# Reordering the start of a fused two-layer kernel and spreading late mixing tiles with GpSimd

### What is the reference?

```python
def _L0_cond_ref(x, embedding, W0, b0, W1, b1, W2, b2, weight, bias_k):
    h = gelu(embedding @ W0 + b0); h = gelu(h @ W1 + b1)
    att = softmax(h @ W2 + b2)                                # (128, 8)
    agg_w = einsum('bk,koi->boi', att, weight[..., 0])        # a 32x32 mix per batch
    return einsum('boi,bih->boh', agg_w, x) + (att @ bias_k)[:, :, None]

def _L0_ffn_ref(x, ...):                                      # 4 active experts of rank 8
    y = x @ W_base.T + b_base
    z = einsum('bth,erh->bter', x, A)
    alpha = softmax(log(prior + EPS) + (x @ router_W.T + router_b)[active])
    return y + 2.0 * (z * alpha) @ Bm

def _L1_cond_ref(x, c, weight, c_weight, bias):               # grouped convolution, 9 taps, 4 groups
    return conv(x, weight) + (c @ c_weight.T)[:, :, None] + bias[None, :, None]

def _L1_ffn_ref(x, base_W, gate_W, lora_A, lora_B):           # 28 experts of rank 8, top 2
    return x @ base_W.T + lora(x, softmax(top_2(x @ gate_W.T)))

x = x + _L0_ffn_ref(_L0_cond_ref(x, ...), ...)
x = x + _L1_ffn_ref(_L1_cond_ref(x, ...), ...)
```

### Which lines change?

The order of steps 0 and 1 is rewritten on three engines. The late mixing blocks no longer go from PSUM to `mix` in 16 copies by ACT and DVE: each of the two copies one bank of `p_mix` whole into SBUF (`mix_raw`) before the steps, and POOL spreads it in 16 copies, 8 in step 0 and 8 in step 1. The rounding and stacking of `b0` move behind the softmax of tile 0, `xt` of tile 2 and the mix of tile 1 move before it, and PE makes both halves of u of tile 3 ahead of the g0 transposition of step 1. W1 is split in two halves earlier, and the first `lows_1` moves behind the transposition and low-rank product of step 2.

```diff
 # POOL
+        def raw_blocks(n, b):
+            rows = slice(b * CH, (b + 1) * CH)
+            return (mix[rows, REST, b * CH + n:(b + 1) * CH:BT],
+                    mix_raw[n * CH:(n + 1) * CH, :].rearrange("p (m t b) -> p t b m", b=BT, t=NT)[:, REST, b])
...
                     pool.tensor_copy(g0s[:, 3 * L0N:K0], beta5[:, s.n(), :]).then_inc(g0_beta_done, 1)
+                    if at(s, 0):
+                        pool.wait_ge(raw_act_done, 1)
+                        pool.wait_ge(raw_dve_done, 1)
+                        pool.wait_ge(mix_zeroed, NT // UNROLL)
+                    if at(s, 0) or at(s, 1):
+                        pool.wait_ge(g0_beta_done, s.c + 1)
+                    if at(s, 0) or at(s, 1):
+                        for n in range(2 * s.c, 2 * s.c + 2):
+                            for b in range(BT):
+                                pool.tensor_copy(*raw_blocks(n, b)).then_inc(mix_rest_done, 1)
+                                pool.wait_ge(mix_rest_done, n * BT + b + 1)
 # ACT
+            xt_high(third)
+            mix_high(second)
+            nc.scalar.copy(mix_raw[:, 0:RAW], p_mix[:, 0:RAW]).then_inc(raw_act_done, 1)
             act.wait_ge(rsw0_mm, 1)
             nc.scalar.copy(b0_raw[3 * L0N:3 * L0N + 3], p_rsw0[3 * L0N:3 * L0N + 3]).then_inc(rsw0_done, 1)
-            act.wait_ge(rsw0_done, 1)
...
-            nc.scalar.copy(b0_round[:], b0_raw[:]).then_inc(b0_round_done, 1)
-            xt_high(third)
-            mix_high(second)
...
+                if at(s, 0):
...
+                    nc.scalar.copy(b0_round[:], b0_raw[:]).then_inc(b0_round_done, 1)
...
+                if at(s, 1):
+                    u_high(t, "a")
...
                 if at(s, 0):
+                    xt_high(s + 3)
                     act.wait_ge(mix_zeroed, NT // UNROLL)
-                if early:
-                    mix_copies(REST, [s.c])
                     u_high(t + 1, "b")
-                    mix_high(s + 2)
-                    xt_high(t + 2)
-                    u_high(t + 1, "a")
-                if at(s, 0):
                     act.wait_ge(ld_a1, 16)
                     nc.scalar.copy(a1_hi[:], a1_sb[:]).then_inc(a1_hi_done, 1)
+                    mix_high(s + 2)
+                    u_high(t + 1, "a")
 # DVE
-            V.scalar_tensor_tensor(b0_stack[:], b0_round[:].bitcast(f32), minus_lo_row[0:K0], b0_raw[:],
-                                   ALU.mult, ALU.add).then_inc(b0_done, 1)
+            V.tensor_copy(mix_raw[:, RAW:2 * RAW], p_mix[:, RAW:2 * RAW]).then_inc(raw_dve_done, 1)
             xt_low(third)
+            mix_low(second)
...
-                    u_low(s + 2, "b")
-                    dve.wait_ge(mix_zeroed, NT // UNROLL)
-                    mix_copies(REST, [2])
-                    mix_low(s + 2)
-                    u_low(s + 2, "a")
-                    xt_low(s + 3)
...
-                    mix_low(s + 2)
-                    mix_copies(REST, [3])
-                    u_low(s + 3, "b")
+                    xt_low(s + 3)
                     dve.wait_ge(rs1_mm, 1)
                     V.tensor_copy(rs1[:], p_rs1).then_inc(rs1_done, 1)
+                    u_low(s + 3, "b")
+                    for n in range(2):
+                        half = slice(n * HC // 2, (n + 1) * HC // 2)
+                        dve.wait_ge(w1_hi_done, n + 1)
+                        V.tensor_tensor(w1_lo[:, half], w_sb[:, half], w1_hi[:, half].bitcast(f32),
+                                        ALU.subtract).then_inc(w1_lo_done, 1)
+                        if n == 0:
+                            u_low(s + 3, "a")
...
 # PE
-                    if (s + -LAG).live():
+                    if (s + -LAG).live() and not at(s, 2):
                         lows_1(s + -LAG)
...
                         u_half(t, "b")
+                        if at(s, 1):
+                            u_half(t, "a")
                         transpose_g0(s)
-                        u_half(t, "a")
+                        if at(s, 1):
+                            pe.wait_ge(a1_lo_done, 1)
+                            pe.wait_ge(rsw0_done, 1)
+                            column_sums(p_rs1, P, a1_hi, a1_lo).then_inc(rs1_mm, 1)
+                        else:
+                            u_half(t, "a")
                         low_rank_0(s)
...
                     if at(s, 2):
+                        lows_1(s + -LAG)
```

More of the change, by code:

```diff
@@ L143, in build @@
         mix = sb("mix", [P, NT, P])
+        mix_raw = sb("mix_raw", [P, CH // BT * BATCH])
         ident = sb("ident", [P, P])
@@ L250, in build @@
         mix_mm, mix_act_done, mix_dve_done = sem("mix_mm"), sem("mix_act_done"), sem("mix_dve_done")
+        raw_act_done, raw_dve_done, mix_rest_done = sem("raw_act_done"), sem("raw_dve_done"), sem("mix_rest_done")
         iota_e_done, a0_done, a0_hi_done, a0_lo_done = sem("iota_e_done"), sem("a0_done"), sem("a0_hi_done"), sem("a0_lo_done")
@@ L328, in mix_blocks @@
                     p_mix[n * CH:(n + 1) * CH, :].rearrange("p (m t b) -> p t b m", b=BT, t=NT)[:, tiles, b])
+        RAW = CH // BT * BATCH // 2
+        def raw_blocks(n, b):
+            rows = slice(b * CH, (b + 1) * CH)
+            return (mix[rows, REST, b * CH + n:(b + 1) * CH:BT],
+                    mix_raw[n * CH:(n + 1) * CH, :].rearrange("p (m t b) -> p t b m", b=BT, t=NT)[:, REST, b])
         def by_slot(z):
@@ L335, in build @@
         W0_ORDER = (0, 2, 1, 3)
-        MIX_FIRST, MIX_ALL = BT * BT // 2, BT * BT
+        MIX_FIRST, MIX_REST = BT * BT // 2, BT * BT
         @block.sync
@@ L469, in mix_high @@
                 if t.i is None and t.c in (0, UNROLL):
-                    act.wait_ge(mix_act_done, MIX_FIRST if t.c == 0 else MIX_ALL)
-                    act.wait_ge(mix_dve_done, MIX_FIRST if t.c == 0 else MIX_ALL)
+                    if t.c == 0:
+                        act.wait_ge(mix_act_done, MIX_FIRST)
+                        act.wait_ge(mix_dve_done, MIX_FIRST)
+                    else:
+                        act.wait_ge(mix_rest_done, MIX_REST)
                 after(act, mixed_mm, t, -4)
@@ L512, in _ @@
             mix_high(first)
+            xt_high(third)
+            mix_high(second)
+            nc.scalar.copy(mix_raw[:, 0:RAW], p_mix[:, 0:RAW]).then_inc(raw_act_done, 1)
             act.wait_ge(rsw0_mm, 1)
             nc.scalar.copy(b0_raw[3 * L0N:3 * L0N + 3], p_rsw0[3 * L0N:3 * L0N + 3]).then_inc(rsw0_done, 1)
-            act.wait_ge(rsw0_done, 1)
-            act.wait_ge(ld_rows_b, 16 * ACT0)
-            act.wait_ge(copied_b, 16 * 4)
-            nc.scalar.copy(b0_round[:], b0_raw[:]).then_inc(b0_round_done, 1)
-            xt_high(third)
-            mix_high(second)
             def step(s):
@@ L535, in step @@
                 early = at(s, 0) or at(s, 1)
+                if at(s, 0):
+                    act.wait_ge(rsw0_done, 1)
+                    act.wait_ge(ld_rows_b, 16 * ACT0)
+                    act.wait_ge(copied_b, 16 * 4)
+                    nc.scalar.copy(b0_round[:], b0_raw[:]).then_inc(b0_round_done, 1)
                 if not early and (s + 2).live():
                     mix_high(s + 2)
-                if at(s, 1):
-                    xt_high(s + 3)
-                elif not early and (s + 4).live():
+                if not early and (s + 4).live():
                     xt_high(s + 4)
@@ L551, in step @@
                                          accum_out=t_sum[:]).then_inc(t_exp_done, 1)
-                if t.live():
+                if t.live() and not at(s, 1):
                     u_high(t, "a")
                 if at(s, 0):
+                    xt_high(s + 3)
                     act.wait_ge(mix_zeroed, NT // UNROLL)
-                if early:
-                    mix_copies(REST, [s.c])
                     u_high(t + 1, "b")
-                    mix_high(s + 2)
-                    xt_high(t + 2)
-                    u_high(t + 1, "a")
-                if at(s, 0):
                     act.wait_ge(ld_a1, 16)
                     nc.scalar.copy(a1_hi[:], a1_sb[:]).then_inc(a1_hi_done, 1)
+                    mix_high(s + 2)
+                    u_high(t + 1, "a")
                 if at(s, 1):
+                    xt_high(s + 3)
+                    mix_high(s + 2)
                     act.wait_ge(ld_w1, 16)
-                    nc.scalar.copy(w1_hi[:], w_sb[:]).then_inc(w1_hi_done, 1)
+                    nc.scalar.copy(w1_hi[:, 0:HC // 2], w_sb[:, 0:HC // 2]).then_inc(w1_hi_done, 1)
+                    u_high(t + 1, "b")
+                    nc.scalar.copy(w1_hi[:, HC // 2:HC], w_sb[:, HC // 2:HC]).then_inc(w1_hi_done, 1)
+                    u_high(t + 1, "a")
+                    xt_high(s + 4)
                 if at(s, 2):
@@ L687, in _ @@
             V.tensor_copy(beta5[:, :, 2], beta5[:, :, 0]).then_inc(beta5_done, 1)
-            dve.wait_ge(b0_round_done, 1)
-            dve.wait_ge(lomask_done, 1)
```

(32 more changed lines are left out.)

### Where does the old version spend its time?

How to read it: one execution, slowest core, us unless ns; L and a number is a source line. 1 busy time by engine, 2 the same in 40 slices (tenths; PEclk the granted TensorE clock), 3 DMA queues, 4 the chain that set the end, 5 groups by cost and what they waited for, 6 DMA issues and landing times.

```text
span 402.3 us, 9559 instructions
## 1 busy us (share of the span) xinstructions
PE 382.8 (95%) x3187; PEld 335.7 (83%) x3187; DVE 288.2 (72%) x979; ACT 125.1 (31%) x384; POOL 19.8 (5%) x95
## 2 busy tenths in 40 slices
PE   5977799999999999999999999999999999999976
PEld 4877787888889888888888898888888889877755
DVE  5547688777778777777777887777777778677854
ACT  5335533332233332233222333222332233222310
POOL 5200000000000000000000000000000000000000
PEclk9998879999999999999999999999999999999999
DMA  7756426476777776666677677666666776766651
GB/s 229 230 163 154 94 70 132 122 175 156 181 171 169 183 178 134 164 160 164 150 175 183 156 183 181 155 149 160 160 159 165 179 170 144 159 157 150 142 106 52
DMA packets 70716, 62.97 MB, mean 157 GB/s; under 512 B 3823, under 2 KB 53199, under 8 KB 70570
## 3 DMA queue, kind: packets, MB, share of 16 engines
q1 hardware_dynamic: 70696, 62.74, 64.1%
q10 hardware_dynamic: 2, 0.00, 0.0%
HBM read 45.69 MB, written 16.91 MB: 156 GB/s over the span
## 4 chain that ended last, share of the span: by engine, by line
PE 84%; DVE 7%; DMA 5%; ACT 2%; issue 1%; SPq 1%; DVEq 0%; ACTq 0%
PE p_chy L853 13%; PE p_chy L847 13%; PE p_chy L848 13%; PE p_u L847 9%; PE p_u L853 8%; PE p_u L848 8%; PE p_chy L983 8%; PE p_t L996 3%; DMA win<-x_scratch 3%; PE p_y L847 2%; PE p_y L848 2%; PE p_y L853 2%; DVE mix L623 1%; DMA w_sb<-in_w 1%; DMA x_scratch<-x 1%
## 5 line engine op out<-in xcount | busy, mean ns | idle before, releaser
L847 PE MATMUL p_u<-w_hi,xt_hi 128*128 128x256 f32 (+1 forms) x256 | 72.0, 307 | 2.5 <-DVE w_lo L609 2.5
L848 PE MATMUL p_u<-w_lo,xt_hi 128*128 128x256 f32 (+1 forms) x256 | 69.6, 297 | 0.0
L717 DVE STREAM_TRANSPOSE c<-p_chy 128x512 f32<-128x512 f32 x32 | 22.9, 717 | 56.6 <-PE p_chy L983 56.2
L480 ACT CAST u_hi<-p_u 128x256 fp32r<-128x256 f32 x64 | 24.8, 387 | 107.1 <-PE p_u L853 107.1
L847 PEld LDWEIGHTS p_u<-w_hi,xt_hi 128*128 128x128 f32 x256 | 50.6, 198 | 3.5 <-DVE w_lo L609 1.8
L525 ACT CAST g1t_hi<-p_t 113x256 fp32r<-113x256 f32 x32 | 11.9, 373 | 125.4 <-PE p_t L996 125.4
L848 PEld LDWEIGHTS p_u<-w_lo,xt_hi 128*128 128x128 f32 x256 | 50.7, 198 | 0.0
L847 PE MATMUL p_chy<-w_hi,c_hi 128*128 128x512 f32 x124 | 49.3, 397 | 0.0
L848 PE MATMUL p_chy<-w_lo,c_hi 128*128 128x512 f32 x124 | 48.8, 394 | 0.0
L853 PE MATMUL p_u<-w_hi,xt_lo 128*128 128x256 f32 (+1 forms) x256 | 44.3, 297 | 1.4 <-DVE xt_lo L590 1.4
L983 PEld LDWEIGHTS p_chy<-win,wc_sb 96*32 96x32 f32 x1024 | 26.7, 111 | 17.4 <-issue 12.8
(11 more groups left out here) (165 smaller groups left out, 747.5 us busy)
## 6 DMA issues: line engine op xcount, KB each, us to landing
win<-x_scratch SPq DMA_DIRECT2D x96, 256.0 KB, 4.4
x_scratch<-x SPq DMA_DIRECT2D x32, 260.0 KB, 2.1
xt_sb<-in_xt SPq DMA_DIRECT2D x32, 256.0 KB, 5.3
x_sb<-in_x SPq DMA_DIRECT2D x32, 256.0 KB, 5.3
out<-y_sb SPq DMA_DIRECT2D x32, 256.0 KB, 4.5
w_sb<-in_w SPq DMA_DIRECT2D x4, 256.0 KB, 5.3
w_sb<-in_w SPq DMA_DIRECT2D x1, 1024.0 KB, 7.4
a_sb<-in_a SPq DMA_DIRECT2D x1, 504.0 KB, 3.9
```

The lines of the kernel that those rows point to most:

```text
L480: nc.scalar.copy(u_hi[:, t.mod(4), cols], p_u[:, banks]).then_inc(u_hi_done[half], 1)
L717: V.transpose(c1[:], p_cv).then_inc(c1_tr, 1)
L847: mm(psum, lhs_hi, rhs_hi, start=start and n == 0, stop=False)
L848: mm(psum, lhs_hi, rhs_lo, start=False, stop=False)
```

### How fast was the old version?

| | before |
|---|---|
| median of 3 runs | 404.41 us (402.56 to 407.03) |
| profiled execution | 404.12 us |
| its span | 402.3 us |
| granted TensorE clock, mean | 0.981 |
| PE busy | 382.8 us (95%) |
| DVE busy | 288.2 us (72%) |
| ACT busy | 125.1 us (31%) |
| POOL busy | 19.8 us (5%) |
| the chain that ended last, by engine | PE 84%, DVE 7%, DMA 5%, ACT 2% |

### Did it help?

Change in run time: -1.2%.

The changed kernel takes 400.39 us (median of 20 runs, 396.81 to 404.48); the kernel before took 404.46 us in 20 runs beside them (402.32 to 409.19). The ratio is 0.988, with a 95% interval of 0.9852 to 0.9908: about 4 us faster. The profiled execution took 401.4 us.

A forecast was written before the change was run, and what follows sets the result against it. It took TensorE as busy throughout past 60 us, waiting on other engines between 20 and 50 us. Gains of 5.5 and about 4 us, less 1.5 to 2 us, left 404.4 - 7.5 = 396.9; predicted 397.0 us, between 392.5 and 402.0.

The forecast's parts named there:

- idle time of PE between 20 and 50 us, 7.6 us, is what there is to win, with the lowered clock that follows it: Between 20 and 50 us: 7.6 us of TensorE idle plus 6.8 us of lowered clock, about 14 us to win.
- the net 7.5 us: Between 20 and 50 us: 5.5 us of idle and about 4 us of lowered clock gone, less 1.5 to 2 us.
- both sources that the forecast named: Between 20 and 50 us: some 5.5 of 7.6 us of TensorE idle gone, and about 4 us of lowered clock.
- the new order pays as well, through the earlier logits of tile 0 and the earlier halves of u: Steps 0 and 1: b0's stack and late transfers leave tile 0's softmax; step 1's softmax hides behind a whole u; unsized separately.
- one term of 9.5 us: Between 20 and 50 us: some 5.5 us of idle and about 4 us of lowered clock, copies and new order together.
- splitting W1 in step 1 makes the softmax of tile 2 wait, 1.5 to 2 us: Steps 1 and 2: the softmax of step 2 probably waits for the split of W1, a loss of 1.5 to 2 us.
- POOL's copies take 0.6 to over 1.5 us and may hold ACT: POOL from about 23 us: 16 copies end between 33 and 48 us or later; tile 4's mix is wanted near 43 us.
- The risk: Step 2: at 2 us a copy POOL ends past 55 us and holds ACT, about 406 us; slower by over 1%: 0.07.
- 397.0 us: Whole kernel: predicted time, between 392.5 and 402.0 us; faster by over 1% 0.74, within 1% 0.19, slower 0.07.
- the term for the middle: Between 20 and 50 us: the net gain of about 7.5 us, after the W1 wait is taken off.

### Why was the prediction right, and where it wasn't?

**The main cause.** The kernel is faster because 16 copies of about 0.56 us have left ACT and DVE for POOL. With only that done, in the old order, the kernel took 399.8 and, run again, 399.5 us (ratios 0.9862 and 0.9864 to the kernel before); with only the new order it took 406.1 us (ratio 1.0043, 1.0002 to 1.0084). The whole change gave 0.988. So the spread alone gives all of the gain that these runs can resolve; run side by side, the two kernels' ratios differed by 0.001, with room for about 0.8% either way.

Call step n the time from the first mix product of tile n to that of tile n+1. The gain lies in step 1, which was 17.4 us before, 10.7 us with the spread alone and 10.0 us with the whole change. In the kernel before the copies of both engines stood in one chain there, which ends at DVE's copy `rs` of the column sum, for which PE's convolution waits (lines of the timelines of ACT, DVE and PE):

```profile
43.09 2.28 ACT L486 COPY mix<-p_chy 32x224 f32<-32x224 f32 x4
...
45.66 0.30 ACT L473 CAST mix_hi<-mix 128x128 fp32r<-128x128 f32 x1
46.00 0.29 DVE L598 TENSOR_TENSOR mix_lo<-mix,mix_hi 128x128 fp32r<-128x128 f32 x1 [1.84 <-ACT mix_hi L473]
46.32 2.34 DVE L623 COPY mix<-p_chy 32x224 f32<-32x224 f32 x4
...
49.03 0.41 DVE L774 COPY rs<-p_chy 128x252 f32<-128x252 f32 x1
49.59 1.94 PE L983 MATMUL p_chy<-win,wc_sb 96*32 96x128 f32 x32 [2.74 <-DVE rs L774]
```

Of the 6.7 us by which step 1 became shorter with the spread alone, 2.7 are this wait and 1.4 a wait for `xt_lo`, which stood behind the copies of step 0; both are gone. About 2.5 more are busy time of PE, 12.1 us before and 9.6 us after for the same matmuls, at a granted clock of 0.84 and 1.00. That the wide copies also free the banks of `p_mix` earlier is not the cause: between 9 and 62 us no wait of PE in the kernel before is for the copies of the mix.

**Forecast: idle time of PE between 20 and 50 us, 7.6 us, is what there is to win, with the lowered clock that follows it.** Right on place and mechanism. From the first mix to that of tile 4 the profile has 54.1 us before and 47.5 us after, 6.6 us less, near the net 7.5 us that were forecast. It comes from both sources that the forecast named, in equal parts: PE's idle time in this stretch fell from 7.7 to 4.5 us, and its busy time, for the same work at a higher clock, from 46.3 to 43.1 us. After it the two profiles run alike: 325.5 and 325.4 us to the end.

**Forecast: the new order pays as well, through the earlier logits of tile 0 and the earlier halves of u.** Half right. Against the spread alone, step 0 is 3.7 us shorter (9.1 against 12.8 us) and step 1 0.7 us. But step 2 is 3.8 us longer (16.5 against 12.7 us), so that over four steps only 0.6 us is left (47.5 against 48.1 us), and the measured times don't show even that. The forecast added both parts into one term of 9.5 us and didn't ask what each would be worth without the other.

**Forecast: splitting W1 in step 1 makes the softmax of tile 2 wait, 1.5 to 2 us.** Right in kind and nearly in size, though not in what it is made of. PE waited 2.5 us for g0 of tile 2. Then the clock fell, as these stretches of the changed kernel show (PE busy for all of both; the number after POOL's is the granted clock):

```profile
52.00:54.00 2.00, 2.00 (x12) 2.00 (x11) 0.00 (x0) 0.00 (x0) 0.00 (x0) 0.55 0.00 0
54.00:56.00 2.00, 2.00 (x11) 1.67 (x10) 0.10 (x1) 0.00 (x0) 0.00 (x0) 0.60 0.00 0
```

Taken as lost full-clock time these are 0.9 and 0.8 us. With the low part of W1 made later on DVE, the wait was 1.6 us, the clock stayed at 1.00 and step 2 took 14.0 us. With the wait left at 2.5 us but no fall of the clock, in a kernel that differed only in extra matmuls at the very start, it took 14.8 us. So of the 2.5 us by which step 2 was too long, about 0.9 is the longer wait and 1.6 the clock after it. The forecast had a wait alone. In all, making the low part later shortened the four steps by 2.2 us. The Trainium skill, "TensorE: Matmul & The Clock Gate", section "What's actually happening", says that the gate's window runs freely, so where a kernel meets it differs from run to run; the same wait of 2.5 us in step 2 with a fall of the clock in three profiles and without one in a fourth agrees with that.

**Forecast: POOL's copies take 0.6 to over 1.5 us and may hold ACT.** The risk did not come true: 0.59 us each in the median, all done by 37.6 us, 11 us before ACT asks for the mix of tile 4. But POOL had a price that the forecast left out. While it copies, many of DVE's operations on SBUF operands take longer. These are DVE's in the new order without POOL's copies (start, us, operation):

```profile
24.98 0.23 DVE L756 TENSOR_SCALAR alpha<-z_exp,z_rec 128x4 f32<-128x4 f32 x1
...
25.70 0.19 DVE L765 TENSOR_TENSOR g0s<-g,g0s 128x32 fp32r<-128x32 f32 x1
...
26.47 0.42 DVE L636 TENSOR_TENSOR u_lo<-p_u,u_hi 128x256 fp32r<-128x256 f32 x1
...
34.26 1.21 DVE L780 TENSOR_TENSOR a_lo<-a_sb,a_hi 128x1008 fp32r<-128x1008 f32 x1
```

and the same operations in the changed kernel, while POOL copies:

```profile
28.52 0.56 DVE L766 TENSOR_SCALAR alpha<-z_exp,z_rec 128x4 f32<-128x4 f32 x1
...
29.84 0.58 DVE L775 TENSOR_TENSOR g0s<-g,g0s 128x32 fp32r<-128x32 f32 x1
...
31.00 0.41 DVE L645 TENSOR_TENSOR u_lo<-p_u,u_hi 128x256 fp32r<-128x256 f32 x1
...
34.84 0.41 DVE L645 TENSOR_TENSOR u_lo<-p_u,u_hi 128x256 fp32r<-128x256 f32 x1
35.55 1.55 DVE L788 TENSOR_TENSOR a_lo<-a_sb,a_hi 128x1008 fp32r<-128x1008 f32 x1 [0.30 <-ACT a_hi L585]
```

`alpha`, `g0s` and `a_lo` grew by 0.33 to 0.39 us, and one copy of POOL took 1.46 us against the median of 0.59. `u_lo`, with one operand in PSUM, did not change, though the one at 34.84 us lies in the middle of POOL's copies. Not every operation is hit: `g`, between `alpha` and `g0s`, took 0.19 us in both kernels. The Trainium skill, "SBUF — State Buffer", section "SBUF: two separate sides", says that DVE and GpSimd share one pair of ports, and that a DVE operation with two SBUF inputs and a GpSimd one that reads SBUF exclude each other: whichever starts first holds the pair for its whole instruction. By that rule, the trace agrees for `g0s`, `a_lo` and `u_lo`. The section counts `tensor_scalar`, which `alpha` is, among the operations that can take the pair as well when their operands meet the conditions of a faster mode; whether `alpha` did, no run here shows.

In the gates of tile 0 this lengthens a chain that PE waits for. With the spread alone, in the old order, it is the whole price: the stack of b0, `g` and the two operations on `g0s` took 0.32, 0.31, 0.39 and 0.39 us more than in the kernel before, 1.4 us together, and step 0 is 1.4 us longer. The new order takes the stack of b0 out of this chain.

**Forecast: 397.0 us.** That is a gain of 7.4 us, and the medians have 4.1 us. The measured 400.4 us is 3.4 us above the forecast, though the term for the middle was off by only 0.9 us. Of the 6.6 us won in the four steps some 2.5 us are lost again elsewhere, by estimate from the medians. What the sum took as fixed isn't: the stretch ahead of the first mix, whose PE work the change doesn't touch, took 22.7 us in the one profile of the kernel before, and 26.5 and 25.9 us in the two of the changed one. At 8 us the changed kernel was 0.6 and 0.1 us behind. The other 3.1 us are in both profiles the speed of PE: equal products were slow up to about 18.5 us in the kernel before and up to 27 or 28 us in the changed one. Why is open. It doesn't come with the change each time. With only later work altered the opening took 23.2 us in another profile. And five of the changed kernel's 20 runs had spans of 394.7 to 395.6 us; less the 47.5 us of the four steps and the 325.4 us behind them, this leaves some 22 to 23 us for the opening, by estimate. But three of the four profiles that have both the new order and the copies by POOL show the longer opening (24.7 to 26.5 us), and none of the four others (22.7 to 23.6 us), so that the change may make it more frequent; that isn't settled. Filling PE's idle time in the first 10 us did not prevent it. Also open is why the new order alone, 2.2 us shorter over the four steps, was not faster in its time; its profile has 3.3 us more behind them.

### What carries over to other kernels?

When copies stand in the queues of the engines that feed TensorE, ahead of something that it waits for, look for those that an idle engine can make from SBUF, and test that part alone before reordering anything around it: here it gave all of the gain that could be measured. A reordering that takes a wait out of one step should be followed through the next two, since work moved ahead of the gates of a later tile brings the wait back there, and the clock may fall behind it, as it did here after a wait of 2.5 us in three profiles of four. Count in that GpSimd's copies stretched DVE's short SBUF operations that ran beside them by 0.3 to 0.4 us each, which adds up in a chain of dependent ones.

### What did the runs show of the hardware?

The granted clock of the profile doesn't tell all of TensorE's speed in the opening. In the kernel before it reads 1.00 from 0 to 20 us, yet a product of 292 columns takes 0.45 us there, and 0.30 us later on at the same reading:

```profile
17.80 0.45 PE L848 MATMUL p_u<-w_lo,xt_hi 128*128 128x292 f32 x1
...
28.05 0.30 PE L848 MATMUL p_u<-w_lo,xt_hi 128*128 128x292 f32 x1
```

Durations of equal matmuls are the better witness. By them the opening runs slowly until about 18.5 us in the kernel before and until about 28 us in the first profile of the changed one, where the granted clock says 0.50 and 0.58. In its second profile it runs as slowly until about 27 us, and there the granted clock reads 1.00; 512 columns take 0.63 us, against 0.40 us in the kernel before:

```profile
20.00:30.00 10.00, 9.02 (x45) 7.97 (x37) 6.12 (x21) 3.52 (x10) 5.18 (x9) 1.00 0.46 137
...
25.09 0.63 PE L889 MATMUL p_chy<-w_hi,ones_r 128*128 128x512 f32 x1
```

PE was slow in these stretches without being idle: in both profiles of the changed kernel it was busy without a gap from about 10 us to their end.

The end has two forms as well. The spread alone, profiled twice, had the same four steps to 0.01 us, and then 329.0 and 325.3 us to the end. A stretch near the end of the first of these profiles:

```profile
380.00:385.00 5.00, 5.00 (x19) 4.43 (x19) 1.76 (x7) 0.09 (x1) 0.00 (x0) 0.51 0.84 161
```

and the like of the second:

```profile
377.00:382.00 5.00, 4.12 (x24) 3.29 (x22) 3.52 (x14) 0.39 (x2) 0.00 (x0) 1.00 1.01 191
```

In the first the clock is at half, 1.2 GHz, after PE had been idle for 1.85 of the 5 us before, and the ending is 3.7 us longer. Differences of 3 us between single profiles of this kernel are therefore no evidence for a change. The steps between the first and the fifth mix product are better evidence: in the two kernels that were profiled twice they repeated, 48.1 and 47.5 us. Even there a fall of the clock that comes or stays away can make 1.6 us, as step 2 of the changed kernel shows with extra matmuls at the very start (14.8 against 16.5 us).
